# Expert products with the weights stationary, a second weight matrix in 112 + 64 rows, and four buffers for scaled rows in a two-block transformer kernel

## The chip, the cores and the metric

The kernel runs on one core of one Trainium2 chip. The metric is the device time of one execution in microseconds. Before the change three executions took 552.7, 555.18 and 558.36 us; the median is 555.18.

## What is computed

The program computes two transformer blocks, each `x + attention(norm(x)) + ffn(norm(x))`, on 1024 tokens of 256 channels in fp32. The change touches the mixture of experts of the first block:

```python
logits = xf @ gate_w.T; scores = softmax(logits)          # 64 experts
gate_vals, idx = top_k(scores, 6)                          # each token goes to 6 experts
xe = xpad[buf]                                             # 128 slots of each expert, 256 channels
h  = silu(einsum('ecd,eid->eci', xe, w1)) * einsum('ecd,eid->eci', xe, w3)    # 176 inner rows
ye = einsum('eci,edi->ecd', h, w2)
routed = (ye[expert, slot] * gate_vals).sum(over the 6)    # scattered back to the tokens
```

Beside it the first block has an attention with 128 heads, each over 32 largest and 32 smallest keys, and a shared feed-forward; the second block a linear attention with decay and a feed-forward with ternary weights.

## The kernel before, in words

All five engines have their own program; they are ordered by semaphores that the code waits for by hand. The work of the first block up to about 120 us makes the keys, the queries, the router and the list of tokens for each expert (`sidx`). Then comes a loop over 16 groups of four experts (`SLOTS = 4`, `NG = 16`); in each group one of the 16 groups of heads of the attention is also worked on, in pieces between the experts. After the loop follow the rest of the first block's sum (`x1_product`), the norm and the second block.

One expert `e` goes through these steps:

- POOL, `token_gather` (L601): an indirect DMA brings 128 rows of `tok_tab` (256 channels and 64 gates, 1280 bytes a row) into one of four buffers `xe`. It waits for the scale of expert e-4, which reads its gate from the same buffer.
- PE, `tokens_T` (L1438): two transposes into bank `PS[0]`; ACT, `tokens_in` (L801), copies them to `xeT`.
- PE, `up` (L1433, the line of the helper `product`): tokens stationary, both first weight matrices moving, 2 products of 352 columns into `PS[1]`. An fp32 product is two passes, so two instructions each.
- ACT, `tanh` (L806); DVE, `hidden` (L1146, L1149): two instructions make silu times the other half, 176 columns each.
- PE, `hidden_T` (L1547): two transposes of 88 columns into `PS[2]`; DVE, `hidden_T` (L1154), copies them to `heT`.
- PE, `down` (L1433): 2 products over 88 rows, 256 columns, into `PS[3]`. It waits until the scale before has read the bank.
- ACT, `scale_out` (L811): multiplies by the gate into `ye`, which has two buffers; it waits for the landing of the routed add of expert e-2, which read the same buffer.
- POOL, `routed_add` (L608): an indirect DMA adds the 128 rows to one of two arrays in DRAM, `routed[e % 2]`. It waits for the landing of the add of e-2, which went to the same array.

POOL issues these in the order gather e+4, add e, gather e+5, add e+1. ACT works in the order exponentials of the attention, tanh of e+1, token copy of e+2, scale of e. PE works in the order tokens of e+1, a piece of the attention (`logits`, `weighted` L1571, `to_natural` L1578), `hidden_T` of e, up of e+1, down of e.

SP issues the weights of each expert into a ring of four: one DMA for the first matrices (L451), two of 80 and 8 rows for the second (L454), as soon as `down` of expert e-4 is through. Once in a group it issues nine transfers of query rows (L491). Before the loop SP issues, in this order: the weights of the first four experts, 16 loads of slot keys (L477), two copies (L482), then the query rows that the first `logits` (L1564) wait for.

Of the kernel before, what the change touches and what calls it, by code (L numbers as in the profile page):

```python
# [25 lines left out]
P = 128  # L26
# [16 lines left out]
IC = INTER // 2  # L43
SROWS = [128, 128, SHARED - 256]
# [9 lines left out]
FC = FF // P  # L54

# [25 lines left out]
def block_kernel(nc, x, consts, w_qk, w_v, w_gate, w_sh13, w_sh2, w_o0, w_13, w_2, maa, td_row, td_col, u_row,  # L81
# [11 lines left out]
    with ctx:  # L93
# [84 lines left out]
        carve(4 * (W13 + 2 * D))  # L178
        w13r = [v3(carve(W13, at=ring_at + r * (W13 + 2 * D)), DC, 2 * INTER) for r in range(4)]
        w2r = [v3(carve(2 * D, IC, at=ring_at + r * (W13 + 2 * D) + W13), 2, D) for r in range(4)]  # L180
# [21 lines left out]
        xe = v3(carve(4 * TAB), 4, TAB)  # L202
        xeT = carve(2 * D).rearrange("p (r c n) -> p r c n", r=2, c=DC)
        th = v3(carve(2 * INTER), 2, INTER)
        ge = v3(carve(2 * INTER), 2, INTER)
        hm = v3(carve(2 * INTER), 2, INTER)
        heT = carve(2 * 2 * P, IC).rearrange("p (r c n) -> p r c n", r=2, c=2)
        ye = v3(carve(2 * D), 2, D)
# [51 lines left out]
        PS = [ctx.enter_context(nc.psum_tensor(f"ps{i}", [P, 512], F32)) for i in range(8)]  # L260

# [62 lines left out]
        s_hTp = sem("hT_in_psum")  # L324
        s_hT = sem("hT_copied")
# [77 lines left out]
        NG = B * 8  # L403
        NORM = 9
# [3 lines left out]
        SLOTS = 4  # L408
# [10 lines left out]
        def _(sp):  # L419
# [38 lines left out]
            w2_v = w_2.rearrange("(g u) p c n -> u p g (c n)", u=SLOTS)  # L458
# [58 lines left out]
            for i in range(2):  # L517
                sp.wait_ge(s_sc[i], 16 * (1 + E // 2))
# [14 lines left out]
        def _(pool):  # L533
# [19 lines left out]
            for i in range(2):  # L553
                nc.gpsimd.dma_start(routed[i].rearrange("(r p) d -> p r d", p=P),
                                    zero[:, 0:D].rearrange("p (a d) -> p a d", a=1).broadcast_to([P, PAD // P, D]))\
                  .then_inc(s_sc[i], 16)
# [1293 lines left out]
```

## Time and profile before

| what | us |
|---|---|
| median of three runs | 555.18 |
| the profiled run | 555.0 |
| its span, first to last instruction | 552.9 |
| PE busy | 447.3 |
| DVE busy | 340.2 |
| POOL busy | 269.1 |
| ACT busy | 220.6 |

The profile is of one execution. Its span runs from the first to the last instruction; the run's time also holds what lies around it. Busy times overlap and do not add up to the span: an engine that is busy half of the time can still set the pace where others wait for it. The table of waits names who waited for whom; the timelines give start and length of instructions, with the idle time before them in brackets and what ended it.

### The profile page before, as it was taken

How to read it: one execution, taken by the hardware profiler on the slowest of the kernel's cores; microseconds unless marked ns; L12 is line 12 of the kernel's file. 1: busy time of each engine (PE TensorE's matmuls, PEld its weight loads, DVE VectorE, ACT ScalarE, POOL GpSimd, SP SyncE). 2: the span in 40 equal slices, each digit the busy share in tenths (PEclk: the TensorE clock that was granted, in tenths of full speed). 3: DMA queues.
4: the chain of work that ended last, by engine and by line, in shares of the span. 5: the costliest groups of instructions: out<-in, count | busy, mean ns of one | idle time of the engine just before them, and what ended most of it. 6: DMA issues, size and time to landing. Idle time of an engine off the chain costs nothing.

```text
span 552.9 us, 9429 instructions
## 1 busy us (share of the span) xinstructions
PE 447.3 (81%) x2672; PEld 279.5 (51%) x2672; DVE 340.2 (62%) x915; ACT 220.6 (40%) x584; POOL 269.1 (49%) x246
## 2 busy tenths in 40 slices
PE   3879583388888989888898888889389799979957
PEld 1554433145555555555555445578133385646536
DVE  5799998735454544545555544531847747768774
ACT  2454413144434444344445443430174643443422
POOL 6161200506666756667666666731165122357663
PEclk9898696569999979999999999999689989999998
DMA  8521494418988879898888888933500000000002
GB/s 314 200 107 47 125 307 106 126 57 224 242 236 230 223 185 240 214 250 231 232 231 223 239 226 221 231 40 84 198 1 1 0 0 1 2 2 2 1 2 76
DMA packets 46052, 78.50 MB, mean 142 GB/s; under 512 B 11129, under 2 KB 26841, under 8 KB 45337
## 3 DMA queue, kind: packets, MB, share of 16 engines
q1 hardware_dynamic: 32552, 52.72, 30.2%
q0 software_dynamic: 13472, 25.44, 21.5%
q8 instruction: 14, 0.23, 0.2%
q14 instruction: 14, 0.11, 0.1%
HBM read 62.37 MB, written 14.97 MB: 140 GB/s over the span
## 4 chain that ended last, share of the span: by engine, by line
PE 35%; POOL 28%; issue 22%; ACT 5%; DVE 5%; DMA 3%; POOLq 0%; DVEq 0%; ACTq 0%
PE ps L1433 25%; POOL routed L608 16%; POOL big L601 11%; PE ps L1719 3%; PE ps L1738 3%; DMA routed<-big 2%; PE ps L1438 1%; DVE big L1410 1%; ACT big L884 1%; PE ps L1731 1%; DMA big<-routed 1%; DVE stats L976 1%; DMA xs<-in_x 1%; ACT xnT L719 1%; ACT big L882 1%
## 5 line engine op out<-in xcount | busy, mean ns | idle before, releaser
L1433 PE MATMUL ps<-big 128*128 128x32 bf16 (+5 forms) x1152 | 234.9, 353 | 20.4 <-ACT big L811 12.9
L1433 PEld LDWEIGHTS ps<-big 128*128 128x128 f32 (+3 forms) x1152 | 152.6, 164 | 81.5 <-ACT big L811 30.4
L601 POOL DMA_INDIRECT big<-tok_tab,big x64 | 63.6, 993 | 112.1 <-ACT big L811 77.4
L608 POOL DMA_INDIRECT routed<-big x64 | 102.0, 1594 | 33.0 <-issue 18.5
L1146 DVE SCALAR_TENSOR_TENSOR big<-big,ps 128x176 f32<-128x176 f32 x64 | 21.6, 338 | 87.0 <-ACT big L806 87.0
L1433 PE MATMUL ps<-xnT,big 128*128 128x512 f32 (+1 forms) x104 | 56.6, 705 | 4.5 <-ACT big L747 2.4
L811 ACT ACTIVATE big<-ps,big 128x256 f32<-128x256 f32 x64 | 30.3, 474 | 73.1 <-DMA routed<-big 64.6
L801 ACT ACTIVATE big<-ps 128x256 f32<-128x256 f32 x64 | 24.6, 384 | 59.0 <-PE ps L1438 58.6
L1154 DVE COPY big<-ps 88x256 f32<-88x256 f32 x64 | 26.8, 419 | 33.9 <-PE ps L1547 33.5
L1438 PE MATMUL ps<-cst,big 128*128 128x128 f32 x144 | 29.0, 288 | 17.4 <-DMA big<-tok_tab,big 14.6
L1433 PEld LDWEIGHTS ps<-xnT,big 128*128 128x128 f32 (+1 forms) x104 | 22.6, 224 | 33.1 <-issue 31.5
L817 ACT ACTIVATE big<-ps 128x512 f32<-128x512 f32 x64 | 34.5, 594 | 6.3 <-PE ps L1564 6.3
L1438 PEld LDWEIGHTS ps<-cst,big 128*128 128x128 f32 x144 | 19.0, 145 | 29.3 <-DMA big<-tok_tab,big 16.1
L806 ACT ACTIVATE big<-ps 128x176 f32<-128x176 f32 x64 | 20.5, 320 | 28.6 <-PE ps L1433 28.4
L1719 PE MATMUL ps<-big 32*128 32x512 f32 x128 | 24.0, 639 | 4.7 <-DVE big L1410 4.7
L1547 PE MATMUL ps<-cst,big 128*88 128x128 f32 x128 | 26.0, 285 | 1.4
L1438 PE MATMUL ps<-cst,xn 128*128 128x128 f32 x48 | 10.3, 339 | 20.0 <-DVE xn L990 16.8
L1564 PE MATMUL ps<-big 72*128 72x512 bf16 x64 | 21.0, 411 | 6.1 <-DMA big<-q_dram 5.8
L1433 PE MATMUL ps<-big,xnT 128*128 128x256 f32 (+1 forms) x96 | 21.1, 373 | 5.3 <-ACT xnT L950 5.3
L1547 PEld LDWEIGHTS ps<-cst,big 128*88 128x88 f32 x128 | 13.5, 124 | 23.3 <-issue 13.8
L1410 DVE TENSOR_TENSOR big<-ps,big 128x512 f32<-128x512 f32 x32 | 21.1, 673 | 5.3 <-PE ps L1719 5.2
L1571 PE MATMUL ps<-big 128*32 128x512 f32 x128 | 17.9, 632 | 6.2 <-ACT big L824 5.4
(196 smaller groups left out, 653.8 us busy)
## 6 DMA issues: line engine op xcount, KB each, us to landing
big<-in_w SPq DMA_DIRECT2D x64, 352.0 KB
big<-in_w SPq DMA_DIRECT2D x64, 160.0 KB
big<-q_dram SPq DMA_DIRECT2D x144, 32.0 KB
big<-idx_dram POOLq DMA_DIRECT2D x4, 1024.0 KB, 6.7
routed<-big POOLq DMA_DIRECT2D x2, 1152.0 KB, 10.4
big<-routed SPq DMA_DIRECT2D x4, 512.0 KB, 5.7
q_dram<-big SPq DMA_DIRECT2D x24, 64.0 KB, 1.8
tok_tab<-xn SPq DMA_DIRECT2D x1, 1280.0 KB, 8.2
```

What stands on the lines that cost most here:

```text
L601: nc.gpsimd.indirect_dma_start(xe[:, e % SLOTS, :], None, tok_tab, bass.IndirectOffsetOnAxis(ap=sidx[:, e:e + 1], axis=0))\
L608: nc.gpsimd.indirect_dma_start(routed[e % 2], bass.IndirectOffsetOnAxis(ap=sidx[:, e:e + 1], axis=0), ye[:, e % 2, :], None, compute_op=AL ...
L801: nc.scalar.activation(xeT[:, u % 2, :, :], PS[0][:, 0:D].rearrange("p (c n) -> p c n", c=DC), ACT.Copy).then_inc(s_xeT, 1)
L811: nc.scalar.activation(ye[:, u % 2, :], PS[3][:, 0:D], ACT.Copy, scale=gate).then_inc(s_y, 1)
L817: nc.scalar.activation(ex[:, c, :], PS[4 + c % 2][:, :], ACT.Exp).then_inc(s_ex, 1)
L1146: nc.vector.scalar_tensor_tensor(ge[:, u % 2, :], th[:, u % 2, :], 1.0, PS[1][:, 0:INTER], ALU.add, ALU.mult).then_inc(s_ge, 1)
L1154: nc.vector.tensor_copy(heT[:, u % 2, :, :], PS[2][0:IC, 0:2 * P].rearrange("p (c n) -> p c n", c=2))\
L1410: nc.vector.tensor_tensor(aring[:, a % 8, :].rearrange("p (h n) -> p h n", h=4), src.rearrange("p (h n) -> p h n", h=4), wmask[:, heads, : ...
L1433: last = nc.tensor.matmul(o, w, m, start=(n == 0), stop=(n == len(pairs) - 1))
L1438: last = nc.tensor.transpose(bank[:, c * P:(c + 1) * P], src[:, c * P:(c + 1) * P], ident)
L1547: last = nc.tensor.transpose(PS[2][0:IC, c * P:(c + 1) * P], hm[:, u % 2, c * IC:(c + 1) * IC], ident)
L1719: nc.tensor.matmul(PS[q][:, :], kT[rows, f, tok(t)], rhead[rows, f, :, tok(t)], start=True, stop=True).then_inc(s_a1p, 1)
```

## The change

The first products keep the weights stationary and move the tokens, so the inner rows come out on the partitions: rows 0 to 111 of each first matrix in a bank's columns 0 to 127 and 128 to 255, the 64 rows left of both side by side, in partitions 0 to 63 and 64 to 127, in columns 256 to 383. `hidden_T` and its copy go away. The second product runs over 112 and 64 rows. The second weight matrix comes in four DMAs (80, 8, 24 and 64 rows of 1 KB) in place of two (80 and 8 rows of 2 KB). `ye` has four buffers; the scale waits for the add of e-4. The bank of the first products is doubled (`PS[1]`, `PS[7]`), so the attention's two banks `PS[6]` and `PS[7]` become one, and `weighted` waits for the end of the normalising steps. The two zero fills of `routed` are each cut into two DMAs, which makes the counts of the waits come out.

```diff
+IA, IB = 112, 64
...
+        W2 = 2 * D
...
+        w2r = [carve(W2, at=ring_at + r * (W13 + W2) + W13) for r in range(4)]
...
+        ye = v3(carve(SLOTS * D), SLOTS, D)
...
+        th, ge, hm = [carve(2 * 2 * P).rearrange("p (r c n) -> p r c n", r=2, c=2) for _ in range(3)]
...
+        h_bank = (PS[1], PS[7])
+        y_bank = PS[3]
+        oT_bank = (PS[5], PS[6])
+        x1_bank = (PS[4], PS[0])
...
+        FILLS = 2
...
-                for rows in (slice(0, 80), slice(80, IC)):
-                    sp.dma_start(w2r[u][rows].rearrange("p c n -> p (c n)").unsqueeze(1), w2_v[u, rows, group, :])\
-                      .then_inc(s_wm[u], 16)
+                for at, col, c, rows in ((0, 0, 0, slice(0, 80)), (80, 0, 0, slice(80, IC)),
+                                         (IC, 0, 1, slice(0, IA - IC)), (0, D, 1, slice(IA - IC, IC))):
+                    sp.dma_start(w2r[u][at:at + rows.stop - rows.start, col:col + D].unsqueeze(1),
+                                 w2_v[u, c, rows, group, :]).then_inc(s_wm[u], 16)
...
             for i in range(2):
-                nc.gpsimd.dma_start(routed[i].rearrange("(r p) d -> p r d", p=P),
...
+                for rows in (slice(0, N), slice(N, PAD)):
...
             def routed_add(e):
                 pool.wait_ge(s_y, e + 2)
-                pool.wait_ge(s_sc[e % 2], 16 * (1 + e // 2))
+                pool.wait_ge(s_sc[e % 2], 16 * (FILLS + e // 2))
...
-                                             ye[:, e % 2, :], None, compute_op=ALU.add)\
+                                             ye[:, e % SLOTS, :], None, compute_op=ALU.add)\
...
-                nc.scalar.activation(th[:, u % 2, :], PS[1][:, 0:INTER], ACT.Tanh, scale=0.5).then_inc(s_th, 1)
+                h1 = h_bank[u % 2][0:IA, 0:4 * P].rearrange("p (c n) -> p c n", c=2)[:, :, 0:P]
+                nc.scalar.activation(th[0:IA, u % 2, :, :], h1, ACT.Tanh, scale=0.5).then_inc(s_th, 1)
...
-                nc.scalar.activation(ye[:, u % 2, :], PS[3][:, 0:D], ACT.Copy, scale=gate).then_inc(s_y, 1)
+                nc.scalar.activation(ye[:, u, :], y_bank[:, 0:D], ACT.Copy, scale=gate).then_inc(s_y, 1)
...
-                scale_out(g * SLOTS + u, u, g * 32 + 16 * (1 + u // 2), gate)
+                scale_out(g * SLOTS + u, u, g * 32 + 16 * (FILLS - 1 + u // 2), gate)
...
             def hidden(e, u):
+                bank = h_bank[u % 2]
+                g, h = ge[:, u % 2, :, :], hm[:, u % 2, :, :]
                 dve.wait_ge(s_th, e + 1)
...
+                nc.vector.scalar_tensor_tensor(g[0:IA], th[0:IA, u % 2, :, :], 1.0, h1, ALU.add, ALU.mult)\
+                  .then_inc(s_ge, 1)
                 dve.wait_ge(s_ge, e + 1)
...
+                nc.vector.scalar_tensor_tensor(h[0:IA, 0, :], g[0:IA, 0, :], 0.5, bank[0:IA, P:2 * P],
+                                               ALU.mult, ALU.mult)
+                nc.vector.scalar_tensor_tensor(h[0:IB, 1, :], g[0:IB, 1, :], 0.5, bank[P - IB:P, 2 * P:3 * P],
+                                               ALU.mult, ALU.mult).then_inc(s_hm, 1)
...
-                product(PS[1][:, 0:2 * INTER],
-                        [(xeT[:, u % 2, c, :], w13r[u % SLOTS][:, c, :]) for c in range(DC)]).then_inc(s_hp, 1)
-
-            def hidden_T(e, u):
+                w = w13r[u % SLOTS]
+                for k in range(2):
+                    product(h_bank[u % 2][0:IA, k * P:(k + 1) * P],
+                            [(w[:, c, k * INTER:k * INTER + IA], xeT[:, u % 2, c, :]) for c in range(DC)])
+                for c in range(DC):
+                    for k in range(2):
+                        last = nc.tensor.matmul(h_bank[u % 2][k * IB:(k + 1) * IB, 2 * P:3 * P],
+                                                w[:, c, k * INTER + IA:(k + 1) * INTER], xeT[:, u % 2, c, :],
+                                                start=(c == 0), stop=(c == DC - 1), skip_group_check=True)
+                last.then_inc(s_hp, 1)
+
+            def down(e, u):
+                w, h = w2r[u % SLOTS], hm[:, u % 2, :, :]
                 pe.wait_ge(s_hm, e + 1)
...
+                last = product(y_bank[:, 0:D], [(h[0:rows, c, :], w[0:rows, c * D:(c + 1) * D])
+                                                for c, rows in enumerate((IA, IB))])
+                last.then_inc(s_yp, 1)
...
+                if g is not first_group:
+                    pe.wait_ge(s_nrm, g * NORM)
...
-                hidden_T(e, u)
                 if g is not LAST or u + 1 < SLOTS:
-                    up(g * SLOTS + (u + 1), u + 1, g * 48 + 48 * (1 + (u + 1) // SLOTS))
+                    up(g * SLOTS + (u + 1), u + 1, g * 80 + 80 * (1 + (u + 1) // SLOTS))
```

## Rows read from the trace of the kernel before

**Rows 1.** The page's part 4: chain that ended last, by line.

```profile
PE ps L1433 25%; POOL routed L608 16%; POOL big L601 11%; PE ps L1719 3%; PE ps L1738 3%; DMA routed<-big 2%; PE ps L1438 1%; DVE big L1410 1%; ACT big L884 1%; PE ps L1731 1%; DMA big<-routed 1%; DVE stats L976 1%; DMA xs<-in_x 1%; ACT xnT L719 1%; ACT big L882 1%
```

**Rows 2.** Timeline of POOL: start us, length us, instruction [idle before, what ended it].

```profile
124.26 1.65 POOL L608 DMA_INDIRECT routed<-big  x1 [0.30 <-issue]
...
310.42 0.99 POOL L601 DMA_INDIRECT big<-tok_tab,big  x1 [1.01 <-ACT big L811]
311.71 1.59 POOL L608 DMA_INDIRECT routed<-big  x1 [0.30 <-issue]
...
314.91 1.60 POOL L608 DMA_INDIRECT routed<-big  x1 [0.30 <-issue]
...
358.45 1.59 POOL L608 DMA_INDIRECT routed<-big  x1 [0.30 <-issue]
```

**Rows 3.** Waits from 124 to 358 us: total us, times, longest us.

```profile
ACT big L811 <- DMA routed<-big: 63.3, 53, 2.9
POOL big L601 <- ACT big L811: 59.2, 46, 2.8
ACT big L801 <- PE ps L1438: 46.0, 45, 3.4
```

**Rows 4.** Source view of L608, the routed add: from issue to landing.

```profile
DMA to landing us min/median/max: 3.8/5.3/6.7
```

**Rows 5.** Source view of L601, the token gather: from issue to landing.

```profile
DMA to landing us min/median/max: 2.9/4.9/7.0
```

**Rows 6.** Timeline of one expert's token transposes, token copy and scale.

```profile
307.52 0.44 PE L1438 MATMUL ps<-cst,big 128*128 128x128 f32 x2
308.00 0.38 ACT L801 ACTIVATE big<-ps 128x256 f32<-128x256 f32 x1 [1.55 <-PE ps L1438]
309.67 0.47 ACT L811 ACTIVATE big<-ps,big 128x256 f32<-128x256 f32 x1 [1.29 <-DMA routed<-big]
```

**Rows 7.** Windows in the loop: stretch, length, busy us of engines, clock, DMA share, GB/s.

```profile
124.00:351.00 227.00, 196.53 (x919) 120.44 (x917) 116.70 (x374) 101.47 (x288) 148.06 (x115) 0.98 0.88 229
...
320.00:322.00 2.00, 0.63 (x3) 0.07 (x1) 0.00 (x0) 0.25 (x1) 0.46 (x1) 1.00 0.96 263
```

**Rows 8.** Windows outside the loop: load of x; load of the second block's weights.

```profile
2.00:4.00 2.00, 0.00 (x0) 0.00 (x0) 0.00 (x0) 0.11 (x1) 2.00 (x1) 1.00 0.94 324
...
390.00:394.00 4.00, 0.00 (x0) 0.00 (x0) 3.82 (x12) 0.00 (x0) 0.55 (x1) 0.58 0.99 390
```

**Rows 9.** Timelines of SP and PE: slot keys, first logits, query rows, second matrix.

```profile
84.01 12.23 SPq L477 DMA_DIRECT2D big<-k_dram  x16
...
109.17 1.01 PE L1564 MATMUL ps<-big 72*128 72x512 bf16 x2 [5.81 <-DMA big<-q_dram]
...
313.09 3.42 SPq L491 DMA_DIRECT2D big<-q_dram  x9
...
317.31 0.80 SPq L454 DMA_DIRECT2D big<-in_w  x2
```

**Rows 10.** Timeline of PE: up and down passes, then six transposes.

```profile
361.19 2.21 PE L1433 MATMUL ps<-big 128*128 128x352 f32 x8
363.24 0.82 PE L1438 MATMUL ps<-cst,big 128*128 128x128 f32 x6
```

**Rows 11.** PE: gate logits by form; then the timeline of second-block passes.

```profile
L1433 PE MATMUL ps<-big,xnT 128*128 128x64 f32 x32 | 3.7, 273 | 0.0
...
475.12 1.08 PE L1738 MATMUL ps<-big 128*32 128x128 f32 x32
476.13 0.49 PE L1750 MATMUL ps<-big 128*128 128x128 f32 x2
476.55 1.14 PE L1719 MATMUL ps<-big 32*128 32x512 f32 x8
```

**Rows 12.** VectorE by line: count, busy us, mean ns, idle before.

```profile
L1154 DVE COPY big<-ps 88x256 f32<-88x256 f32 x64 | 26.8, 419 | 33.9 <-PE ps L1547 33.5 <-issue 0.3
```

**Rows 13.** Timeline of PE at the last expert's down product.

```profile
377.36 0.89 PE L1433 MATMUL ps<-big 88*128 88x256 f32 x3 [0.60 <-DVE big L1154]
```

More of the change, by code:

```diff
@@ L54 @@
 FC = FF // P
+SLOTS = 4
 CONST = {}
@@ L177, in block_kernel @@
         ring_at = used[0]
-        carve(4 * (W13 + 2 * D))
-        w13r = [v3(carve(W13, at=ring_at + r * (W13 + 2 * D)), DC, 2 * INTER) for r in range(4)]
-        w2r = [v3(carve(2 * D, IC, at=ring_at + r * (W13 + 2 * D) + W13), 2, D) for r in range(4)]
+        W2 = 2 * D
+        carve(4 * (W13 + W2))
+        w13r = [v3(carve(W13, at=ring_at + r * (W13 + W2)), DC, 2 * INTER) for r in range(4)]
+        w2r = [carve(W2, at=ring_at + r * (W13 + W2) + W13) for r in range(4)]
         q32 = v3(carve(2 * N, at=ring_at), 2, N)
@@ L517, in _ @@
             for i in range(2):
-                sp.wait_ge(s_sc[i], 16 * (1 + E // 2))
+                sp.wait_ge(s_sc[i], 16 * (FILLS + E // 2))
                 for b in range(B):
@@ L553, in _ @@
             for i in range(2):
-                nc.gpsimd.dma_start(routed[i].rearrange("(r p) d -> p r d", p=P),
-                                    zero[:, 0:D].rearrange("p (a d) -> p a d", a=1).broadcast_to([P, PAD // P, D]))\
-                  .then_inc(s_sc[i], 16)
+                for rows in (slice(0, N), slice(N, PAD)):
+                    n = (rows.stop - rows.start) // P
+                    nc.gpsimd.dma_start(routed[i][rows, :].rearrange("(r p) d -> p r d", p=P),
+                                        zero[:, 0:D].rearrange("p (a d) -> p a d", a=1).broadcast_to([P, n, D]))\
+                      .then_inc(s_sc[i], 16)
             def split_v(b):
@@ L1214, in x1_add @@
                 dve.wait_ge(s_x1p, t + 1)
-                nc.vector.tensor_tensor(xs[:, t, :], PS[4 + t % 2][:, 0:D], xs[:, t, :], ALU.add).then_inc(s_x1, 1)
+                nc.vector.tensor_tensor(xs[:, t, :], x1_bank[t % 2][:, 0:D], xs[:, t, :], ALU.add).then_inc(s_x1, 1)
             def group(g, b, k, after=None):
@@ L1540, in up @@
                 pe.wait_ge(s_xeT, e + 1)
-                product(PS[1][:, 0:2 * INTER],
-                        [(xeT[:, u % 2, c, :], w13r[u % SLOTS][:, c, :]) for c in range(DC)]).then_inc(s_hp, 1)
-            def hidden_T(e, u):
-                pe.wait_ge(s_hm, e + 1)
-                for c in range(2):
-                    last = nc.tensor.transpose(PS[2][0:IC, c * P:(c + 1) * P],
-                                               hm[:, u % 2, c * IC:(c + 1) * IC], ident)
-                last.then_inc(s_hTp, 1)
-            def down(e, u):
-                pe.wait_ge(s_hT, e + 1)
-                product(PS[3][:, 0:D], [(heT[:, u % 2, c, :], w2r[u % SLOTS][:, c, :]) for c in range(2)])\
-                    .then_inc(s_yp, 1)
+                w = w13r[u % SLOTS]
[10 more added lines that the diff above has]
+                w, h = w2r[u % SLOTS], hm[:, u % 2, :, :]
+                pe.wait_ge(s_hm, e + 1)
+                last = product(y_bank[:, 0:D], [(h[0:rows, c, :], w[0:rows, c * D:(c + 1) * D])
+                                                for c, rows in enumerate((IA, IB))])
+                last.then_inc(s_yp, 1)
             sk_v = sk.rearrange("p (g c) n -> p c g n", c=4)
@@ L1565, in logits @@
                                  start=True, stop=True).then_inc(s_lp, 1)
+            first_group = 0
             def weighted(g):
@@ L1577, in to_natural @@
                 for t in range(TPB):
-                    last = nc.tensor.transpose(PS[7][:, tok(t)], avT[:, tok(t)], ident)
+                    last = nc.tensor.transpose(PS[6][:, tok(t)], avT[:, tok(t)], ident)
                 last.then_inc(s_natp, 1)
@@ L1585, in oT_transposes @@
                     pe.wait_ge(s_oT, t - 1)
-                transposes(onat[:, t, :], PS[6 + t % 2], s_oTp)
+                transposes(onat[:, t, :], oT_bank[t % 2], s_oTp)
             def x1_product(t):
@@ L1592, in x1_product @@
                     pe.wait_ge(s_x1, t - 1)
-                product(PS[4 + t % 2][:, 0:D],
+                product(x1_bank[t % 2][:, 0:D],
                         [(oT[:, c, tok(t)], wo0[:, c, :]) for c in range(DC)] +
@@ L1624, in _ @@
             tokens_T(0, 16)
-            up(0, 0, 48)
+            up(0, 0, 80)
             pe.wait_ge(s_hs, 3)
@@ L1629, in _ @@
                 logits(0, c, slice(0, 1))
-            weighted(0)
+            weighted(first_group)
             pe.wait_ge(s_tsum, 1)
```

23 lines of the change are left out of this document (4 added, 19 removed).

## The prediction

> **What bounds the kernel now.** I read first the chain that ended last, by line [rows 1]: after TensorE's helper line, the two indirect transfers of the expert loop, the routed add of L608 and the token gather of L601, hold 27% of the span. Next the timeline of POOL [rows 2]: the first routed add starts at 124.26 us, the one of the 60th expert at 358.45, so 59 rounds take 234.2 us, 3.97 us an expert. Between 311.71 and 314.91 two adds stand 3.20 us apart with nothing but gather, add and two gaps of 0.30 between them: POOL's own floor, and proof that every other engine can do an expert in about 3.20 when no one waits. Then the table of waits in the loop [rows 3]. ScalarE's scale (L811) waits 63.3 us for the routed add's transfer, and POOL's gather waits 59.2 us for that scale. So a ring sets the pace: with two buffers, the scale of expert e+2 may not write until the add of e has landed. Its price: 5.3 us from issue to landing, median [rows 4], and 2.04 us from the scale's start to the next add's start (309.67 [rows 6] to 311.71 [rows 2]: scale, gather, gaps), 7.34 us for two experts, 3.67 for one. The measured 3.97 is 8% above this ring of medians; the transfers' spread (3.8 to 6.7) does that.
>
> The third wait [rows 3], 46.0 us of L801 for the token transposes, is a second ring close behind. A gather lands 4.9 us after its issue [rows 5]; from the transposes' start to the copy's end are 0.86 us (307.52 to 308.38); the scale queued behind that copy takes 0.47 [rows 6], and the next gather starts 0.28 after the scale (309.67 + 0.47 to 310.42 [rows 2, 6]). That is 6.5 us for two experts, 3.25 for one.
>
> **The change part by part.**
>
> *Four buffers for scaled rows.* The scale of e then waits for the add of e-4, landed long before; the 63.3 us leave ScalarE. POOL's add of e still waits for e-2, now on POOL itself, and queued behind it are all later gathers: at a round of 3.7, add e-2 was issued 7.4 us before and landed after 5.3, at worst 6.7 [rows 4], so this wait opens in time. What is late next is the largest of these: POOL 3.20 [rows 2]; the gather ring 3.25; the adds on one array 5.3/2 = 2.65; the DMA engines. In the loop they are busy 0.88 of the time [rows 7], 0.88 x 3.97 = 3.49 us per expert if they never paused. Full two-microsecond stretches reach 0.96 [rows 7].
>
> *Second weight matrix in four pieces.* The bytes stay, but 88 rows of 2 KB become 176 of 1 KB. The load of x, in 1 KB rows, ran at 324 GB/s with the engines 0.94 busy, 345 at a full share; one with rows of 10 KB ran at 390 with 0.99 [rows 8]. Rows of 2 KB lie between, so the loss on the 176 KB is between nothing and 0.06 us (0.52 against 0.46). I take 0.06: 3.55 us of DMA work. At a share of 0.96 this is 3.55/0.96 = 3.70 us a round, the largest of the list, and my round. The Trainium skill, page "DMA: Bandwidth & Descriptors", section Bandwidth, rules that transfers under 64 KB are dominated by their descriptors; it speaks against pieces of 8 and 24 KB. No row here prices one on the engines; by the rule the round would stay near 3.97, the second rival's case.
>
> SP issues five transfers an expert for three. Two pieces take 0.80 us [rows 9], 0.40 each: five issues are 2.0 an expert, and per four experts the nine query transfers take 3.42, in all 11.4 us, 2.9 an expert, under 3.70. A late one is covered, since weights are asked for three experts ahead. Before the loop nothing covers them: the 16 slot-key loads (L477) start at 84.01 behind the first four experts' pieces in the same queue, and the first logits wait 5.81 us for query transfers still further down it [rows 9]. Eight more issues at 0.40 are 3.2 us on the path. Below: 0, if the stored keys come late anyway; I take 3.2, since SP issues these loads without a break.
>
> *Up product with weights stationary.* Before: up and down are eight passes from 361.19 to 363.24 [rows 10], 2.05 us for 4x352 + 4x256 columns, 0.84 ns a column: up 1.18, a pass over 128 columns 0.108. Removed: two transposes, 0.22 (six take 0.82 with a tail, [rows 10]). New: eight passes with 112 columns of weights and eight with 64, 128 tokens each. Does loading weights hide? Passes that load 128x128 fp32 weights and move only 64 columns took 3.7/32 = 0.116 us each [rows 11], so a load fits in about 0.11 and hides under 0.108 of columns: eight wide passes are 0.86 to 0.93. Two passes between other shapes took 0.42 (476.13 to 476.55, [rows 11]), 0.21 a pass, the upper bound. The 64-wide passes go to two halves of the array. Thirty-two passes of 32 columns took 1.01 us (475.12 to 476.13) instead of 32 x 0.108 = 3.5 [rows 11]: quarters run side by side. Quarters all the way would be 0.86; the other 0.15 goes to entering and leaving the shape. Eight halves cost 0.43 if they pair up, 0.86 if not. I take 0.93 + 0.43 + 0.15 = 1.5 us (1.3 to 2.5). TensorE per expert: 3.20 - 0.22 - 1.18 + 1.5 = 3.3, below 3.70; it hides. If that cover goes, 0.1 an expert shows.
>
> *Rest.* The hidden rows lose the PSUM copy (0.42, [rows 12]) and gain one instruction on VectorE, in a path that now has a whole unit between up and down. The added wait of the attention product for the last normalise step stands on PE before that product in the third unit of a group; the step runs in the first, so a whole unit (3.97) covers it, and behind it only PE's own queue would stand. The two more zero fills are issued by POOL at the start, where it then idles for v. The two banks for h, and the moved banks of the attention output, have no one waiting on the path. All at nothing.
>
> *The last experts.* After the loop TensorE has more to do than the transfers. The last down product waits 0.60 for the copy [rows 13], behind transposes of 0.22: 0.8 goes.
>
> **Sum.** 59 x (3.97 - 3.70) = 15.9 gained, 0.8 at the end, 3.2 lost before the loop: -13.5. The profiled run took 555.0 (span 552.9 and 2.1 around it), the median is 555.18, so the two agree: 541.5.
>
> **Rivals.**
> *The gather ring and POOL let go further.* If the DMA engines run at a share of 1, the round is 3.3 to 3.5: 59 x 0.55 = 32 gained, 3 lost, about 526. For: 0.99 with large rows [rows 8]. Against: gathers and adds land later the fuller the queues are.
> *The DMA engines already bound it*, or the small pieces cost them what the ring gains, which takes 3.97 x 0.96 - 3.55 = 0.26 us of their work: round 3.9 to 4.0, 59 x 0.02 = 1 and 0.8 gained, 3.2 lost: about 556, no change. For: share 0.88 now. Against: it reached 0.96 with the same mix, and ScalarE's wait is on one landing.
> *TensorE becomes the bound, slower.* If each wide pass costs 0.21, as the pair between other shapes did, up takes 8 x 0.21 + 0.86 = 2.5, an expert 3.20 - 1.40 + 2.5 = 4.3: 59 x 0.33 = 20 lost and 3 before the loop, about 577. It decides from an up product of 2.2 us (3.97 reached), 0.14 a pass. For: sixteen weight loads where four were. Against: 0.116 in a long run of passes.
>
> **Chances.** The forecast (535 to 549) 0.57; further gain (below 535) 0.12; no change 0.20; slower 0.11. A measurement of this kernel tells about 1%, 5.6 us, from no change: faster 0.67, same 0.21, slower 0.12. The range for 8 in 10: it leaves out most of the slower case and the far half of the larger gain, 527 to 558; the likeliest case alone is 535 to 549.
>
> **What would show it.** Right: adds in POOL's timeline 3.6 to 3.8 us apart; ScalarE's wait for the routed transfer gone; the largest wait in the loop that for token transposes; DMA share 0.93 to 0.97; first add at about 127.5; up product near 1.5 us from first to last pass, with the 64-wide passes overlapping. Wrong: the share stays at 0.88 with a round of 3.9; landings rise above 6 us; a gather on POOL stands behind an add that waits for its array; TensorE without idle time at a round above 3.5.

## The result and the profile after

| | before | after |
|---|---|---|
| median of 20 runs each, us | 551.54 | 559.70 |
| lowest and highest, us | 549.66, 558.36 | 555.76, 562.66 |
| span of the profiled execution, us | 552.9 | 560.8 |

The ratio is 1.0132, with a 95% interval of 1.0103 to 1.0161: the change makes the kernel slower by 1.3%, where 541.5 us, 2.5% less, were predicted. The measured median lies outside the range of 527 to 558. (The 555.18 us that the prediction starts from are the median of the first three of the 20 runs.)

POOL's timeline of after (start, length, instruction, idle before it): the routed adds of the first, the 60th and the last expert, as in [rows 2].

```profile
126.58 1.64 POOL L615 DMA_INDIRECT routed<-big  x1 [0.31 <-issue]
...
359.46 1.60 POOL L615 DMA_INDIRECT routed<-big  x1 [0.30 <-issue]
...
381.72 1.55 POOL L615 DMA_INDIRECT routed<-big  x1 [6.58 <-ACT big L819]
```

59 rounds take 232.9 us, 3.95 each, where before they took 3.97 [rows 2]. The four stretches of the two profiled executions, with the last add of before at 379.25:

| stretch | before | after | difference | predicted |
|---|---|---|---|---|
| to the first add | 124.26 | 126.58 | +2.3 | +3.2 |
| 59 rounds | 234.19 | 232.88 | -1.3 | -15.9 |
| 60th to last add | 20.80 | 22.26 | +1.5 | -0.8 |
| last add to the end | 173.65 | 179.08 | +5.4 | 0 |

So the loop is where the forecast failed. In the chain that ended last, here by engine, POOL's transfers, which held 27% in [rows 1], are nearly gone:

```profile
PE 63%; DVE 12%; SPq 11%; DMA 6%; ACT 4%; issue 3%; POOL 1%; DVEq 0%
```

The loop's window of after (columns as in [rows 7]: length, busy time of PE, PEld, DVE, ACT, POOL, granted clock, DMA share, GB/s), and its table of waits from 124 to 360 us, which answers [rows 3]:

```profile
127.00:359.00 232.00, 228.42 (x1530) 138.92 (x1532) 119.10 (x381) 106.21 (x291) 152.68 (x118) 1.00 0.91 228
...
POOL big L608 <- ACT big L819: 76.5, 54, 21.1
ACT big L814 <- PE ps L1554: 64.9, 60, 1.8
ACT big L808 <- PE ps L1445: 62.1, 60, 1.3
PEld ps L1440 <- ACT big L808: 33.5, 59, 1.4
PEld ps L1440 <- issue: 31.0, 121, 0.8
...
POOL routed L615 <- issue: 19.0, 60, 0.9
POOL big L608 <- DMA routed<-big: 5.4, 6, 0.9
```

ScalarE's 63.3 us for the routed transfer [rows 3] are gone, as forecast. But no other engine waits long for a transfer either: PE is busy 228.4 of 232 us, 98%, at the full clock. ScalarE waits for PE, and POOL and VectorE for ScalarE. One unit of TensorE, from token transposes to token transposes:

```profile
309.58 0.44 PE L1445 MATMUL ps<-cst,big 128*128 128x128 f32 x2
309.85 0.60 PE L1574 MATMUL ps<-big 72*128 72x512 bf16 x2
310.49 1.13 PE L1440 MATMUL ps<-big 128*112 128x128 f32 x8
311.55 0.66 PE L1554 MATMUL ps<-big 128*64 128x128 f32 x8
312.13 1.33 PE L1440 MATMUL ps<-big 112*128 112x256 f32 x4
313.39 0.44 PE L1445 MATMUL ps<-cst,big 128*128 128x128 f32 x2
```

It takes 3.81 us (309.58 to 313.39); the third of each group, with the attention product of 128x512 in it, takes 4.27, so a group of four holds 15.7. Of the 3.81, 0.91 pass before the first up pass, 1.06 go to eight wide passes (112 columns of weights), 0.58 to eight narrow ones (64), 1.26 to the down product. The weight loads of the same unit (PEld) show where the down product loses its time:

```profile
310.49 0.93 PEld L1440 LDWEIGHTS ps<-big 128*112 128x112 f32 x8 [0.54 <-ACT big L808]
311.55 0.42 PEld L1554 LDWEIGHTS ps<-big 128*64 128x64 f32 x8
312.13 0.30 PEld L1440 LDWEIGHTS ps<-big 112*128 112x128 f32 x2 [0.17 <-issue]
312.76 0.29 PEld L1440 LDWEIGHTS ps<-big 64*128 64x128 f32 x2 [0.33 <-issue]
313.39 0.20 PEld L1445 LDWEIGHTS ps<-cst,big 128*128 128x128 f32 x2 [0.33 <-issue]
```

The loads stand still for 0.17 us between the narrow passes and the down product, for 0.33 ahead of its 64-row part and for 0.33 behind it, and the trace shows nothing that they wait for. At each of these places the tile shape (rows by columns of weights) changes.

### The profile page after: what moved, and what is told of

It is laid out like the page before. It is cut to its first block, busy times and chain, and to the rows that moved or that the text cites. A ratio compares the mean times of both kernels' runs of the same rounds, so it can differ in the third digit from the quotient of the medians.

```text
span 560.8 us, 11064 instructions
## 1 busy us (share of the span) xinstructions
PE 479.9 (86%) x3312; PEld 298.1 (53%) x3312; DVE 338.8 (60%) x915; ACT 224.0 (40%) x584; POOL 269.6 (48%) x248
## 4 chain that ended last, share of the span: by engine, by line
PE 63%; DVE 12%; SPq 11%; DMA 6%; ACT 4%; issue 3%; POOL 1%; DVEq 0%
PE ps L1440 38%; PE ps L1554 6%; PE ps L1445 5%; PE ps L1732 3%; PE ps L1751 3%; SPq L459 3%; SPq L496 3%; PE ps L1585 2%; DMA big<-in_w 2%; SPq L449 2%; PE ps L1574 2%; DVE big L1038 2%; SPq L482 2%; DVE big L1035 2%; DVE big L1042 2%
## 5 line engine op out<-in xcount | busy, mean ns | idle before, releaser
L1440 PE MATMUL ps<-big 128*112 128x128 f32 (+5 forms) x1408 | 237.2, 312 | 9.7 <-issue 3.0
L1440 PEld LDWEIGHTS ps<-big 128*112 128x112 f32 (+4 forms) x1408 | 160.4, 163 | 89.9 <-issue 48.1
L608 POOL DMA_INDIRECT big<-tok_tab,big x64 | 64.0, 1000 | 114.2 <-ACT big L819 76.5
L1157 DVE SCALAR_TENSOR_TENSOR big<-big,ps 112x256 f32<-112x256 f32 x64 | 26.9, 421 | 116.7 <-ACT big L814 116.7
L814 ACT ACTIVATE big<-ps 112x256 f32<-112x256 f32 x64 | 24.5, 383 | 74.6 <-PE ps L1554 74.6
L1554 PE MATMUL ps<-big 128*64 128x128 f32 x512 | 43.0, 290 | 0.0
L1445 PE MATMUL ps<-cst,big 128*128 128x128 f32 x144 | 31.0, 302 | 6.6 <-DMA big<-tok_tab,big 4.8
L1554 PEld LDWEIGHTS ps<-big 128*64 128x64 f32 x512 | 27.3, 138 | 8.6 <-issue 0.5
L1445 PEld LDWEIGHTS ps<-cst,big 128*128 128x128 f32 x144 | 14.8, 142 | 28.3 <-issue 20.9
L1445 PE MATMUL ps<-cst,xn 128*128 128x128 f32 x48 | 10.8, 352 | 20.0 <-DVE xn L998 17.3
L1440 PEld LDWEIGHTS ps<-big,xnT 128*128 128x128 f32 x96 | 16.9, 208 | 7.7 <-ACT xnT L958 5.5
L1445 PEld LDWEIGHTS ps<-cst,xn 128*128 128x128 f32 x48 | 7.3, 178 | 24.8 <-issue 13.9
```

The source lines that it names most:

```text
L608: nc.gpsimd.indirect_dma_start(xe[:, e % SLOTS, :], None, tok_tab, bass.IndirectOffsetOnAxis(ap=sidx[:, e:e + 1], axis=0))\
L814: nc.scalar.activation(th[0:IA, u % 2, :, :], h1, ACT.Tanh, scale=0.5).then_inc(s_th, 1)
L1157: nc.vector.scalar_tensor_tensor(g[0:IA], th[0:IA, u % 2, :, :], 1.0, h1, ALU.add, ALU.mult)\
L1440: last = nc.tensor.matmul(o, w, m, start=(n == 0), stop=(n == len(pairs) - 1))
L1445: last = nc.tensor.transpose(bank[:, c * P:(c + 1) * P], src[:, c * P:(c + 1) * P], ident)
L1554: last = nc.tensor.matmul(h_bank[u % 2][k * IB:(k + 1) * IB, 2 * P:3 * P], w[:, c, k * INTER + IA:(k + 1) * INTER], xeT[:, u % 2, c, :], s ...
```

## Experiments

"Round" is the time from the first to the 60th routed add of the profiled execution, over 59. Ratios are to the kernel before on the same chip, with 95% intervals.

### Which part of the change costs

**Four buffers alone**, with the zero fill of `routed` in two parts, as in the change.

```diff
-        ye = v3(carve(2 * D), 2, D)
+        ye = v3(carve(SLOTS * D), SLOTS, D)
...
-                nc.scalar.activation(ye[:, u % 2, :], PS[3][:, 0:D], ACT.Copy, scale=gate).then_inc(s_y, 1)
+                nc.scalar.activation(ye[:, u, :], PS[3][:, 0:D], ACT.Copy, scale=gate).then_inc(s_y, 1)
```

> The kernel before with one part of the change alone: four buffers for scaled rows (and the zero fills cut in two, which the counts need). Theory A, that the four buffers do release the loop and that TensorE's new products took the gain back: rounds of 3.3 to 3.6 us, ScalarE's wait for the routed add gone, time 15 to 35 us below the kernel before. Theory B, that POOL and the DMA engines hold the loop near 3.9 whatever TensorE does: round 3.9, time within 3 us of before.

Measured: 533.37 us, ratio 0.962 [0.957, 0.967], round 3.57. Its window and two of its waits:

```profile
123.00:333.00 210.00, 194.24 (x943) 124.51 (x942) 119.49 (x380) 102.36 (x291) 152.28 (x118) 1.00 0.96 253
...
PEld ps L1441 <- DMA big<-tok_tab,big: 21.3, 30, 1.6
POOL routed L611 <- DMA routed<-big: 17.3, 13, 2.1
```

The DMA share is 0.96 and waits for DMA have taken the place of the ring: the part of the prediction on the four buffers held, and this part alone beats both kernels.

**The change with two buffers.** The only edit is `ye` back to two buffers.

> The changed kernel with two buffers for scaled rows, so the stationary weights alone. Theory A (TensorE sets the round of the changed kernel at 3.9): the two-buffer ring, 3.67 in medians, joins a TensorE unit of 3.9, rounds 4.1 to 4.2, 8 to 15 us above the changed kernel. Theory B (the loop stays near 3.9 by POOL and DMA): within 3 us of the changed kernel.

Measured: 561.24 us, ratio 1.013 [1.009, 1.018], round 3.95; ScalarE waits 5.1 us in all for the routed transfers. The four buffers, worth 0.40 us a round in the old order, are worth nothing here: TensorE is slower than the ring. The first expectation had TensorE right, but let the ring add to it, and missed.

**The pieces alone.** The kernel before, `w2` in four transfers of 80, 8, 80 and 8 rows of 1 KB.

> The kernel before with the second weight matrix in four DMAs of 80, 8, 80 and 8 rows of 1 KB, nothing else. If the pieces cost only SP's issue time before the loop: first routed add 2 to 3.5 us later, round unchanged, 2 to 4 us above before. If short pieces cost the DMA engines 0.26 us an expert: landings later, round 4.1 or more, 10 us or more above before.

Measured: 555.01 us, ratio 0.998 [0.994, 1.003], first add 127.78 (3.5 later), round 3.90. Eight more issues on SP before the loop do cost what was predicted; in a loop that the ring sets, the pieces cost nothing.

### What makes TensorE's round

**Inner rows as two halves of 88.** One shape for all passes, the old transfers of `w2`, four buffers.

```diff
-                for k in range(2):
-                    product(h_bank[u % 2][0:IA, k * P:(k + 1) * P],
...
+                for i in range(4):
+                    last = product(h_bank[u % 2][0:IC, i * P:(i + 1) * P],
+                                   [(w[:, c, i * IC:(i + 1) * IC], xeT[:, u % 2, c, :]) for c in range(DC)])
                 last.then_inc(s_hp, 1)
```

> The changed kernel with the inner rows as two halves of 88 instead of 112 and 64: sixteen up passes in one shape, down over 88 and 88 rows, the second matrix in two DMAs as before, four buffers kept. Theory A with shape changes as the cost (0.17 into down, 0.33 before and 0.33 after its 64-row part, wide passes at 0.13 beside a 64-wide shape): up 1.8, down 0.86, round 3.5 to 3.6, some 20 us below the changed kernel. If instead loading weights for 128 columns costs 0.13 a pass in any shape: up 2.1, round 3.8 to 3.9, 2 to 8 us below the changed kernel.

Measured: 545.81 us, ratio 0.985 [0.980, 0.991], round 3.76. Up and down are 20 passes in 2.68 us (301.55 to 304.23 in PE's timeline), 0.22 less than the 2.90 of after. The passes cost what the first expectation gave them (1.8 and 0.86), but its round of 3.5 to 3.6 was missed: three units of 3.54 and one of 4.41, with the attention product, make 3.76.

**The 64-row pass of the down product over 80 rows.** Rows 64 to 79 of `hm` are set to zero once, and the 16 rows of `w2` beside them are loaded with the first group.

```diff
-                    for c, rows in enumerate((IA, IB))])
+                    for c, rows in enumerate((IA, 80))])
```

> The changed kernel with the second down pass over 80 rows in place of 64 (the 16 more are zeros, set once), so that it keeps the tile shape of the passes beside it. Four more SP transfers before the loop cost 1.6 us there. Theory (each change to the 64-row shape and back stops TensorE for 0.33 us, which the down product pays once more than before): down falls from 1.26 to 0.85 to 0.95 us, round from 3.95 to 3.55 to 3.65, time 541 to 547. Rival (the idle time is the weight load of a pass behind wide columns, not the shape): down stays 1.2 to 1.3, round 3.9 to 3.95, 559 to 562.

Measured: 553.45 us, ratio 1.001 [0.997, 1.005], round 3.85. PE's timeline:

```profile
303.50 1.13 PE L1446 MATMUL ps<-big 112*128 112x256 f32 x4
304.47 0.38 PE L1451 MATMUL ps<-cst,big 128*128 128x128 f32 x2
...
308.16 0.60 PE L1580 MATMUL ps<-big 72*128 72x512 bf16 x2
310.06 1.12 PE L1446 MATMUL ps<-big 128*112 128x128 f32 x8 [1.30 <-DMA big<-in_w]
```

More rows, less time: the down product takes 0.97 instead of 1.26, so 0.29 us of it was the change to 64 rows and back. Units without a wait and without the attention product take 3.47 (304.47 to 307.94). But the round fell by 0.10 only, not by 0.3, and the expected 3.55 to 3.65 were missed: once in four experts TensorE now waits for weights.

**Token transposes ahead of the down product**, in three kernels: after, the halves of 88, and before with four buffers.

```diff
-                if g is not LAST or u + 1 < SLOTS:
-                    tokens_T(u + 1, ...)
...
+                if g is not LAST or u + 2 < SLOTS:
+                    tokens_T(u + 2, ...)
                 pe.wait_ge(s_y, e + 1)
                 down(e, u)
```

> The changed kernel, with only the token transposes of expert e+2 moved ahead of the down product of e. It prices the wait of the up product for the token copy (0.54 us in three units of four, 0.84 in the fourth, a part of it TensorE's own issue). Theory (TensorE's round of 3.95 is 0.5 of that wait, 0.4 of shape changes in the down product, and the rest passes): round 3.4 to 3.6, time 532 to 542. Rival (the wait is mostly a change of tile shape that stays, or the tokens come late instead): round 3.75 to 3.95, 550 to 560.

> The changed kernel with inner rows in two halves of 88 (one tile shape, as before it), and the token transposes of expert e+2 issued ahead of the down product of e instead of behind it. Theory (TensorE's own order sets its round: between the transposes and the up product it stands 0.53 us an expert for the copy of the tokens): 20 passes of up and down 2.7 us stay, the 0.5 us go, round 3.76 falls to 3.4 to 3.6 unless the DMA engines hold it at 3.55 to 3.6; time 532 to 537. Rival (the DMA engines, at a share of 0.93, already set the 3.76): round 3.7 to 3.76 and 543 to 546, the wait only moves from the copy to the gather's landing.

> The kernel before with four buffers for scaled rows, and the token transposes of expert e+2 issued ahead of the down product of e. With the four buffers alone the round was 3.57 at a DMA share of 0.96 and 533.4 us. Theory (the DMA engines set that round): no gain in the loop, round 3.55 to 3.6; at the most 1 us in the last experts; 531 to 534. Rival (TensorE's wait for the token copy set a part of it): round 3.4 to 3.5, 525 to 529.

Measured: 576.89 us, ratio 1.044 [1.039, 1.049], round 4.23 in the first; 546.41, ratio 0.988 [0.981, 0.994], 3.75 in the second (3.76 without the edit); 539.46, ratio 0.976 [0.971, 0.981], 3.73 in the third (3.57 without). None gained, and in the first and the third both expectations were missed. In the third TensorE's weight loads wait 48.5 us for gathered tokens and its passes 24.1 of the same time, where with four buffers alone they waited 21.3 and 9.8: transposes that come late now hold the down product back, and with it the scale and the next gather. The first lost most, and its rows show by what; the last line is a window with the granted clock in the third column from the end:

```profile
287.58 0.60 PE L1574 MATMUL ps<-big 72*128 72x512 bf16 x2
290.20 2.04 PE L1440 MATMUL ps<-big 128*112 128x128 f32 x8 [2.02 <-DMA big<-in_w]
292.18 1.12 PE L1554 MATMUL ps<-big 128*64 128x128 f32 x8
...
290.20:293.40 3.20, 3.20 (x17) 2.62 (x18) 0.00 (x0) 0.05 (x1) 1.22 (x1) 0.51 1.09 283
```

After a wait of 2.02 us the clock is granted at 0.51, the lower of its two levels (1.2 GHz), for 3.2 us, and eight wide passes take 2.0 us instead of 1.0: this wait costs 2 us and then some 1.6 more. In the loop TensorE waits for weights once in nearly every group, 14 times for 22.6 us in all, each 1.2 to 2.1; the clock fell behind six of these waits and stayed at 1.00 behind the other eight, one of which was of 2.02 too. Why the weights are later here than in after was not settled.

### Why the repaired TensorE stays at 3.85

In the run with 80 rows the weights of a group's second expert are asked for 5.7 to 6.7 us before use, behind the nine query transfers, the others 6.4 to 8.9 (third to 15th group). SP is one candidate for the wait: an expert's five transfers take it 2.75 us with their gaps, the query transfers 3.65, in all 14.6 of a group's 15.4 us. The pieces of `w2` are the other.

**Three pieces** of 88, 24 and 64 rows instead of four, in the run with 80 rows; and with early transposes as well.

```diff
-                for at, col, c, rows in ((0, 0, 0, slice(0, 80)), (80, 0, 0, slice(80, IC)),
+                for at, col, c, rows in ((0, 0, 0, slice(0, IC)),
```

> The changed kernel with the second down pass over 80 rows (the 16 more are zeros), and w2 in three transfers an expert instead of four (88, 24 and 64 rows). With four pieces the 80 rows gave units of 3.56 us on TensorE but a round of 3.85, since once in four experts TensorE stood for weights; SP issued without a pause, 2.75 us for each expert's five transfers and 3.65 for the query's nine, 14.6 of the group's 15.4 us. Theory (SP's issue time took the place of the shape changes): SP falls to 2.2 an expert, 12.5 a group; the wait for weights goes; round 3.65 to 3.72, first add 1.6 us sooner, time 542 to 547. Rival (the weights come late because of their small pieces on the DMA engines): round stays 3.8 to 3.85, 550 to 553.

> The changed kernel with three repairs: the second down pass over 80 rows, w2 in three transfers an expert, and the token transposes of expert e+2 ahead of the down product of e. Theory (TensorE's order then holds 3.3 to 3.4 us an expert, SP 3.1, so the DMA engines set the round as in the kernel before with four buffers): round 3.55 to 3.65 at a share of 0.95 or more, time 535 to 541. Rival (early transposes wait for the gathered tokens and hold the down product back, as in the kernel before): round 3.7 to 3.8, 544 to 550.

Measured: 551.42 us, ratio 0.996 [0.992, 1.000], round 3.85, although SP now waits 40.1 us for PE in the loop; with early transposes 552.90, ratio 1.000 [0.995, 1.004], round 3.86, where both expectations were missed. So SP's issue time is not what holds the loop.

**The pieces in the kernel before with four buffers**: two even halves of 88 rows, then 88, 24 and 64 rows.

```diff
-                for rows in (slice(0, 80), slice(80, IC)):
-                    sp.dma_start(w2r[u][rows].rearrange("p c n -> p (c n)").unsqueeze(1), w2_v[u, rows, group, :])\
+                for c in range(2):
+                    sp.dma_start(w2r[u][:, c, :].unsqueeze(1), w2_v[u, :, group, c * D:(c + 1) * D])\
```

```diff
-                for rows in (slice(0, 80), slice(80, IC)):
+                for c, rows in ((0, slice(0, IC)), (1, slice(0, 24)), (1, slice(24, IC))):
```

> The kernel before with four buffers for scaled rows, its w2 asked for as two halves of 88 rows of 1 KB in place of 80 and 8 rows of 2 KB: as many transfers as before, so SP is left out of it, in a loop that the DMA engines set (3.57 at a share of 0.96). Theory (rows of 1 KB cost the engines 0 to 0.06 us an expert): round 3.55 to 3.64, time 533 to 537. Rival (small pieces are dear on the engines, 0.26 us an expert): round 3.8 and more, 546 to 549.

> The kernel before with four buffers for scaled rows, its w2 asked for in three pieces of 88, 24 and 64 rows of 1 KB, as in the changed kernel's layout, into the same places as before. With two even halves of 88 rows the loop stayed at 3.57. If the uneven pieces cost the DMA engines work (in the loops of the changed layout they moved 250 to 254 GB/s for a full share, here 262 to 265): round 3.70 to 3.75, 541 to 545. If not: 3.55 to 3.60, 532 to 536.

Measured: even 531.17 us, ratio 0.963 [0.956, 0.971], round 3.57; uneven 539.69, ratio 0.967 [0.960, 0.975], round 3.70. Rows of 1 KB cost nothing. Three uneven pieces cost 0.12 us an expert by the two profiled loops; the two ratios alone do not tell the kernels apart. TensorE waits for weights once in nearly every group there too:

```profile
PE ps L1436 <- DMA big<-in_w: 17.0, 14, 2.6
```

**The repaired change with even halves.** The matrix comes as rows 0 to 87 and 88 to 175. These are other rows than the two passes need, so what is computed differs; TensorE's instructions are those of the runs with 80 rows.

```diff
+                for at, col, c, rows in ((0, 0, 0, slice(0, IC)), (0, D, 1, slice(0, IC))):
```

> The changed kernel with the second down pass over 80 rows, and w2 asked for as two even halves of 88 rows of 1 KB, one for each pass. For 88 to 111 of the first pass and all of the second these are other rows than the product needs (the former stay those of the first group), so what is computed differs, and only the time is meant; TensorE's instructions are those of the run with 80 rows and three pieces, at 3.85 a round. If the uneven pieces make the second expert's weights late (0.12 us an expert in the loop of the kernel before): the wait of 0.6 to 1.2 us goes, round TensorE's own 3.65 to 3.70, 539 to 544. If they are late for another reason: round 3.80 to 3.85, 548 to 552.

> The same as the run with 80 rows and even halves (what is computed differs in the same way), with the token transposes of expert e+2 ahead of the down product of e. TensorE's order then holds 3.3 to 3.4 us an expert. If the wait for the token copy was a part of TensorE's round: round 3.55 to 3.62, set by the DMA engines as in the kernel before with four buffers, 534 to 538. If early transposes wait for the gathered tokens and hold the down product back, as they did there: 3.70 to 3.75, 541 to 546.

Measured: 539.57 us, ratio 0.977 [0.970, 0.985], round 3.68; with early transposes 546.19, ratio 0.988 [0.981, 0.994], round 3.80. The window of the first has PE at 98% again:

```profile
130.00:192.00 62.00, 60.55 (x442) 43.02 (x441) 33.37 (x107) 30.24 (x83) 43.63 (x35) 1.00 0.96 250
```

So behind the shape change stand the pieces of `w2`, 0.17 us an expert, and behind these TensorE once more, at 3.68. The early transposes lose here too, and more than either expectation had it. TensorE's passes wait for gathered tokens 27 times, 17.1 us in all, where without the edit they waited once; once in the loop the clock fell behind such a wait, to 0.52 from 306.8 to 310.0:

```profile
305.28 0.44 PE L1450 MATMUL ps<-cst,big 128*128 128x128 f32 x2 [1.61 <-DMA big<-tok_tab,big]
305.55 1.04 PE L1445 MATMUL ps<-big 112*128 112x256 f32 x4
306.43 0.59 PE L1579 MATMUL ps<-big 72*128 72x512 bf16 x2
306.86 1.83 PE L1445 MATMUL ps<-big 128*112 128x128 f32 x8
```

**Nine query transfers as three**, in the run with 80 rows and three pieces, and in the first kernel of the next section.

```diff
-                    for ap in range(PARTS):
-                        first = (a * PARTS + ap) * 2 * Q4
-                        sp.dma_start(qx[first:first + 2 * Q4, :, :].rearrange("r c n -> r (c n)").unsqueeze(1),
-                                     q_v[a, :, group, :]).then_inc(s_qxl, 16)
+                    n = PARTS * 2 * Q4
+                    sp.dma_start(qx[a * n:(a + 1) * n, :, :].rearrange("r c n -> r (c n)").unsqueeze(1),
+                                 q_v[a, :, group, :].unsqueeze(0).broadcast_to([PARTS, 2 * Q4, 1, 4 * S])).then_inc(s_qxl, 16)
```

> The changed kernel with the second down pass over 80 rows (the 16 more are zeros), w2 in three transfers, and each group's nine query transfers asked for as three, each of which reads its 8 rows three times. In the run without the last part the second expert of each group waited for its weights 0.6 to 1.2 us: they are asked for behind the query transfers, 6.2 us ahead of use, where the others have 7.4 to 8.7. If that place in SP's queue is the cause: they are asked for 2.2 us sooner, the wait goes, round from 3.85 to TensorE's own 3.65 to 3.70, 539 to 543. If the DMA engines are (share 0.94): round 3.80 to 3.85, 546 to 551, the wait moves elsewhere.

> The kernel before with four buffers, the weights of experts 1 to 3 behind the first slot keys and query rows, and each group's nine query transfers as three. The bytes stay. If the DMA engines set the loop: round 3.52 to 3.57; before the loop SP issues six fewer ahead of the first logits, which waited 0.77 us for them: 0.5 to 1 us; 528 to 530. If SP's queue held the weights of the second expert back in this loop too: round 3.45 to 3.5, 523 to 527.

Measured: 594.43 us, ratio 1.068 [1.058, 1.078], round 4.49; and 570.78, ratio 1.023 [1.016, 1.030]. Both expectations missed: in the first, the second experts' weights were asked for 7.9 to 11.0 us before use and still came late, while the DMA share fell to 0.78 to 0.87. A share that falls while transfers are late suggests that some DMA engines had too much and others nothing. The run therefore says nothing of SP's queue.

The Trainium skill, page "DMA: Bandwidth & Descriptors", section "Why a DMA increments its semaphore by 16 and not by 1", has a transfer run on as many engines, up to 16, as divide the slowest dimension of both its sides; a source that is read three times has a slowest dimension of 3. The low share agrees with that; which engines worked no row here shows.

### The start

**Weights of experts 1 to 3 behind the first slot keys and query rows**, on top of four buffers; and the same with even halves.

```diff
-            for u in range(SLOTS):
-                weights(u, slice(0, 1))
+            weights(0, slice(0, 1))
...
             q_rows(slice(0, 1))
+            for u in range(1, SLOTS):
+                weights(u, slice(0, 1))
```

> The kernel before with four buffers for scaled rows, and the weights of experts 1 to 3 of the first group asked for behind the slot keys and the first query rows instead of ahead of them. Theory (SP's issues are on the path before the loop, 0.4 us each): nine issues fewer ahead of the slot keys, first add at 119 to 120 instead of 122.8, the loop as before at 3.57; time 529 to 531. Rival (the stored keys or the stored query come late anyway): first add 122 to 123, 532 to 534.

> The kernel before with four buffers, w2 in two halves of 88 rows of 1 KB, and the weights of experts 1 to 3 behind the first slot keys and query rows: the three edits that gained or cost nothing alone. Round 3.54 to 3.57 as with each alone, first add 121 to 122: 526 to 531. If the early landing of the gather (4.1 us instead of 4.9 with 1 KB rows, before the four buffers) still counts: round 3.50, 522 to 526.

Measured: 530.49 us, ratio 0.962 [0.955, 0.969], first add 121.89; 530.42, ratio 0.962 [0.953, 0.970], first add 122.01. Nine issues fewer ahead of the keys took 0.9 us off, not the 2.8 to 3.8 expected. The logits' wait for the query fell from 5.67 to 0.77, but they start only 1.2 sooner (107.84 against 109.06): the first token gather landed 3.7 later (103.16 against 99.49), and the first up product stands ahead of the logits on PE. Why the gather landed later was not settled. The four fastest kernels (four buffers alone, with even halves, and the two here: 0.962, 0.963, 0.962, 0.962) can't be told apart.

## Why the prediction was wrong

**The ring and the four buffers: right.** ScalarE's wait went, and alone the edit gave a round of 3.57 at a DMA share of 0.96; the prediction's 3.49 us of transfers at that share are 3.64. One part missed: POOL's wait for the add of e-2, said to open in time, took 17.3 us there, in 13 waits.

**The pieces: 3.70 came out by luck.** The forecast, 3.55 us of DMA work at a share of 0.96, was a round of 3.70, and four buffers with uneven pieces ran at 3.70. But the forecast was 3.64 and 0.06 for rows of 1 KB; measured were 3.57, nothing for rows of 1 KB (3.57 again), and 0.12 for pieces that are uneven or more in number. The two errors cancel. The cost shows as weights that land late, not as a mean share. The rule from the Trainium skill that spoke against small pieces ("DMA: Bandwidth & Descriptors", section Bandwidth) points the right way for the piece of 24 KB, the only one under 64 KB there, with half the 0.26 us that the rival needed; no run sets the size of a piece apart from the number of pieces.

**SP before the loop: right in sign.** +3.2 predicted; +2.3 in after, +3.5 in the run with the pieces alone. After's rows that answer [rows 9]:

```profile
87.35 12.21 SPq L482 DMA_DIRECT2D big<-k_dram  x16
...
111.28 1.01 PE L1574 MATMUL ps<-big 72*128 72x512 bf16 x2 [8.11 <-DMA big<-q_dram]
```

In the loop SP's term was too small: five transfers are 2.75 us with their gaps, not 2.0.

**"TensorE per expert: 3.20 - 0.22 - 1.18 + 1.5 = 3.3, below 3.70; it hides": the step that failed.** TensorE does not hide, it sets the round, at 3.9. The prediction's own last sign of being wrong, TensorE without idle time at a round above 3.5, is what came. By its own terms:

| term | predicted | measured |
|---|---|---|
| transposes to first up pass | 0.93 (3.20 - 2.05 - 0.22) | 0.91 |
| eight wide passes | 0.93 | 1.06 |
| eight narrow passes | 0.43 + 0.15 | 0.58 |
| down product | 0.87 (2.05 - 1.18) | 1.26 |
| one unit | 3.31 | 3.81 |
| mean of the four units of a group | 3.3 | 3.92 |

Three errors. The largest, 0.39: the down product was left at its old price, although its second half goes from 88 rows to 64 and so to another tile shape; 0.29 of it went with 80 rows, and the change from the narrow passes to the down product stays. The Trainium skill, page "TensorEngine Tiling (Array Packing)", section Key Properties, says that a change of the tiling mode drains TensorE, without a figure; the trace agrees, with 0.17 to 0.33 us of idle weight loading at the three changes around the down product. The prediction saw this for the narrow passes (0.15) and not for the down product.

Next, 0.13 on the wide passes. Windows of 0.01 us at 310.87 and 311.60 of after show the second and third of the eight, then the eighth and the first two narrow ones:

```profile
310.69 0.38 PE L1440 MATMUL ps<-big 128*112 128x128 f32 x2
...
311.34 0.27 PE L1440 MATMUL ps<-big 128*112 128x128 f32 x1
311.55 0.33 PE L1554 MATMUL ps<-big 128*64 128x128 f32 x2
```

From the second to the eighth they stand 0.108 us apart, as forecast: loading weights hides here. The first takes 0.20 (310.49 to 310.69), behind the wait for its tokens, and 0.21 pass from the eighth to the first narrow one, at one more change of shape.

Last, 0.11: 3.20, taken as "proof that every other engine can do an expert" in that time, is one unit of four, and one of the shorter ones. PE's timeline of before, with that unit (3.26 on PE, 311.17 to 314.43) and the next:

```profile
311.17 0.38 PE L1438 MATMUL ps<-cst,big 128*128 128x128 f32 x2
...
314.43 0.39 PE L1438 MATMUL ps<-cst,big 128*128 128x128 f32 x2
315.00 1.06 PE L1571 MATMUL ps<-big 128*32 128x512 f32 x8 [0.18 <-ACT big L824]
...
318.32 0.38 PE L1438 MATMUL ps<-cst,big 128*128 128x128 f32 x2
```

The next, with the attention product, takes 3.89, of which 0.18 is a wait; in after such a unit is longer than the others by 0.46. A floor has to be read over a whole period of the loop.

With these, 3.9 stands above 3.70 and the loop is TensorE's. The rival "TensorE becomes the bound" had the right engine, with the wrong place and price (4.3, from an up product of 2.5; that took 1.64), and 0.11 of the chance.

**The last experts: wrong by the same step.** The wait for the copy of h went, but the chain there is TensorE too, and its units are longer: +1.5 for -0.8. With 80 rows this stretch took 21.3 us for 22.3.

**Behind the last add** nothing was predicted, and 5.4 us are more. This stretch took 172.7 to 178.1 us in the experiments other than those with merged query loads, with no order by layout: 178.1 with four buffers alone, 173.1 with even halves added to them, 173.0 with 80 rows and three pieces, 176.2 in the change with two buffers. It goes with the granted clock from 118 to 135 us behind the last add: 0.80 in after and the three experiments of 177.8 us and more, 0.83 and 0.84 in the two of 176.2, 0.95 to 1.00 in before and all the shorter ones. So this part of the profiled pair can't be put down to the change. The medians differ by 8.2 us, and the first three stretches of the profiled pair hold only 2.5 of it. As the two profiled executions took 3.5 and 3.0 us more than their medians, no trace here shows where the rest lies in the others; this was not settled.

Still open: whether the number of `w2`'s pieces or their uneven rows make the weights late.

## What to carry over

An engine's floor is the sum over one whole period of the loop, product by product, with a price for each change of tile shape; one fast iteration proves nothing about the longer ones. When an edit joins two parts, price each against the bound that the other leaves: four buffers gained 3.8% alone and nothing under a TensorE that was made slower by the other part. Before an instruction is moved ahead of another, look at what it waits for: the early transposes put a gather's landing ahead of a product that had been ready.

## What was not expected of the hardware

- A pass over 80 rows with zeros in it is cheaper than one over 64: 0.97 against 1.26 us for the down product, by the changes of shape that it saves.
- A wait of 2.02 us on TensorE was followed by 3.2 us at half clock (0.51), so that a late transfer was paid nearly twice; of the 14 waits for weights in that loop, 1.2 to 2.1 us each, this happened behind six.
- Three transfers that each read their source rows three times made the loop far slower than nine that read them once: rounds of 4.49 for 3.85, with the same bytes.
